# A language model block: the second attention loop in a new order, with fewer small steps

### What is the reference?

```python
h = embed(...)                                            # 64 x 128 x 192
h = h + attention_1(layernorm(h))
y = layernorm(h)                                          # h stays for the last sum
x = y + attention_2(layer_norm(y, ln1_g, ln1_b))          # 12 heads of 16
xn = layer_norm(x, ln2_g, ln2_b).reshape(B * N, C)
logits = xn @ gate_w                                      # 8 experts
top_logits, top_idx = top_k(logits, 2)
gates = softmax(top_logits)
moe = sum over both of gates * (gelu(xn @ w1[e] + b1[e]) @ w2[e] + b2[e])
return h + x + moe
```

### What was edited?

The second attention is rearranged, and three things beside it. The first scale of each sequence (three numbers per token from one variance) takes one addition of three columns, one power of three columns and one product, where there were two additions, a power of two columns and two products. The logits are no longer copied out of the bank before the two largest are looked for; the factor 1/64 moves into the exponential. Of the two gates only the first is calculated on VectorE, the exponential goes to the row itself, and the expert stage multiplies them; a row is 197 numbers long instead of 196. The cast of the slots stands apart from the scatter. Each engine's order of steps and their distances are new. The folds of the experts' first bias are done one chunk of 128 columns per turn, 48 turns, in place of one expert with six chunks per turn, 8 turns. The rows of the first two expert tiles are loaded at the end of the second stage, ahead of its barrier, into the memory of its weights.

```diff
-ROW = D + 4
+ROW = D + 5
...
@@ sync, end of the second stage
             table.pad_queues(sp, route, mix)
+            for u in range(4):
+                sp.wait_ge(queued[u], 8 * n_seq)
+            sp.wait_ge(table.padded[0], 16)
+            sp.wait_ge(table.padded[1], 16 * (N_EXP - 1))
+            sp.wait_ge(table.table_ready, 3)
+            sp.wait_ge(weights_ready, 1)
+            for j in range(2):
+                table.load_rows(sp, route, j, j)
             for e in range(mix.EARLY):
                 sp.wait_ge(mix.lo_ready, 3 * e + 3)
-                sp.wait_ge(mix.folded, N_EXP)
                 mix.load(sp, A, mix.STAGES + e)
@@ gpsimd
-                nc.gpsimd.tensor_scalar(spread[u % 2][:, 0:1], moments1[u % 2][:, 1:2], LN_EPS, None, ALU.add)
-                nc.gpsimd.tensor_scalar(spread[u % 2][:, 1:2], moments1[u % 2][:, 1:2], 1.0 + LN_EPS, LN_EPS * LN_EPS, ALU.mult, ALU.add)
-                nc.gpsimd.tensor_tensor(scale1[u % 2][:], spread[u % 2][:], both_pow[:], ALU.pow)
-                nc.gpsimd.tensor_tensor(back[u % 2][:], spread[u % 2][:, 1:2], scale1[u % 2][:, 1:2], ALU.mult)
-                nc.gpsimd.tensor_tensor(undo[u][:], back[u % 2][:], scale1[u % 2][:, 0:1], ALU.mult)
+                nc.gpsimd.tensor_scalar(spread[u % 2][:], offset[:], moments1[u % 2][:, 1:2], None, ALU.add)
+                nc.gpsimd.tensor_tensor(scale1[u % 2][:], spread[u % 2][:], powers[:], ALU.pow)
+                nc.gpsimd.tensor_tensor(undo[u][:], scale1[u % 2][:, 2:3], scale1[u % 2][:, 0:1], ALU.mult)
...
             def turn(run):
-                run(add_x1, 5)
                 run(first_scale, 0)
                 run(second_scale, 4)
+                run(take_slots, 7)
+                run(take_token, 7)
                 run(expert_numbers, 5)
-                run(gap_of, 5)
+                run(count_up, 7)
                 run(one_hot, 5)
                 run(places, 6)
                 run(either, 5)
+                run(add_x1, 4)
+                run(gap_of, 5)
                 run(enqueue, 7)
@@ scalar
-                nc.scalar.activation(e2[:], gap[:], ACT.Exp)
+                nc.scalar.activation(rows[u][:, SECOND], gap[:], ACT.Exp, scale=1.0 / W_SCALE)
...
             def turn(run):
-                run(v_high, 2)
-                run(second_exp, 6)
-                run(take_ot, 4)
-                run(take_xm, 5)
-                run(take_xt, 1)
-                run(exps, 2, 1, 1)
-                run(exps, 2, 0, 1)
-                run(exps, 2, 1, 0)
-                run(exps, 2, 0, 0)
+                run(pt_high, 2, 1)
                 run(counts, 6)
-                run(pt_high, 2, 1)
                 run(pt_high, 2, 0)
                 run(take_q, 1)
                 run(z_high, 0)
                 run(take_k, 1)
                 run(z2_high, 4)
+                run(v_high, 1)
+                run(second_exp, 6)
+                run(take_ot, 3)
+                run(take_xm, 4)
+                run(take_xt, 0)
+                run(exps, 1, 0, 1)
+                run(exps, 1, 1, 1)
+                run(exps, 1, 0, 0)
+                run(exps, 1, 1, 0)
@@ vector
-            def take_logits(t, u):
-                nc.vector.tensor_scalar(logits[:], bank_w[1][:, LOGITS], 1.0 / W_SCALE, None, ALU.mult)
+            logits = bank_w[1][:, LOGITS]
...
             def gates(t, u):
-                nc.vector.tensor_scalar(den[:], e2[:], 1.0, None, ALU.add)
-                nc.vector.reciprocal(first_gate[:], den[:])
-                nc.vector.tensor_tensor(rows[u][:, D + 2:D + 3], first_gate[:], e2[:], ALU.mult)
-                nc.vector.tensor_tensor(rows[u][:, D + 3:ROW], first_gate[:], rows[u][:, D + 2:D + 3], ALU.subtract)
+                nc.vector.reciprocal(rows[u][:, FIRST], den[:])
...
             def turn(run):
-                run(make_x1, 8)
-                run(take_logits, 9)
-                run(second_stats, 8)
-                run(largest, 9)
-                run(second_moments, 8)
-                run(largest_at, 9)
-                run(slots, 11)
-                run(gates, 10)
-                run(row_sums, 7)
-                run(make_z, 4)
-                run(normalise, 7)
-                run(make_z2, 8)
-                run(pt_low, 6, 1)
-                run(pt_low, 6, 0)
-                run(z_low, 4)
-                run(z2_low, 8)
-                run(v_low, 5)
-                run(minima, 5, 1)
-                run(first_moments, 2)
-                run(minima, 5, 0)
                 run(first_stats, 0)
+                run(first_moments, 0)
+                run(both, 8)
+                run(second_stats, 5)
+                run(second_moments, 5)
+                run(largest, 6)
+                run(row_sums, 4)
+                run(largest_at, 6)
+                run(make_z, 1)
+                run(normalise, 4)
+                run(gates, 8)
+                run(make_z2, 5)
+                run(pt_low, 3, 1)
+                run(pt_low, 3, 0)
+                run(z_low, 1)
+                run(z2_low, 5)
+                run(v_low, 2)
+                run(slots, 7)
+                run(minima, 2, 1)
+                run(minima, 2, 0)
+                run(make_x1, 4)
@@ tensor
             def turn(run):
+                run(weigh_values, 3, 0)
+                run(project, 1, 0)
+                run(weigh_values, 3, 1)
+                run(gate_logits, 5)
+                run(transpose_prob, 2, 1, 1)
+                run(transpose_prob, 2, 0, 1)
+                run(transpose_prob, 2, 0, 0)
+                run(count, 6)
+                run(transpose_prob, 2, 1, 0)
+                run(project, 1, 1)
                 run(project_v, 1)
+                run(fold, 3)
+                run(transpose_o, 3)
                 run(scores_all, 1)
                 run(transpose_z2, 4)
                 run(transpose_z, 0)
                 run(project_out, 3)
-                run(gate_logits, 4)
-                run(project, 0, 0)
-                run(weigh_values, 2, 1)
-                run(weigh_values, 2, 0)
-                run(transpose_prob, 1, 0, 1)
-                run(count, 5)
-                run(transpose_prob, 1, 1, 1)
-                run(transpose_prob, 1, 1, 0)
-                run(transpose_prob, 1, 0, 0)
-                run(fold, 2)
-                run(transpose_o, 2)
-                run(project, 0, 1)
@@ expert stage, vector
-                nc.vector.tensor_tensor(more[:], x[:, :, META + 3], is_first[:], ALU.mult)
+                nc.vector.tensor_tensor(more[:], x[:, :, META + 4], is_first[:], ALU.max)
-                nc.vector.tensor_tensor(gate[u][:], x[:, :, META + 2], more[:], ALU.add)
+                nc.vector.tensor_tensor(gate[u][:], x[:, :, META + 3], more[:], ALU.mult)
```

More of the change, by code:

```diff
@@ L144, in phases @@
         mix = Mixture(h_all, kept, sem)
-        table = TileTable(route.tiles, kept, sem)
+        table = TileTable(route.tiles, given.qk, kept, sem)
         with ExitStack() as ctx, phase_semaphores(nc) as own:
@@ L817, in second_attention @@
     moments1 = ring("u_moments1_", [P, 2], F32)
-    spread = ring("u_spread", [P, 2], F32)
-    scale1 = ring("u_scale1_", [P, 2], F32)
-    back = ring("u_back", [P, 1], F32)
+    spread = ring("u_spread", [P, 3], F32)
+    scale1 = ring("u_scale1_", [P, 3], F32)
     undo = ring("u_undo", [P, 1], F32, 4)
@@ L845, in second_attention @@
     tokens = sb("u_tokens", [P, n_seq], F32)
-    first_gate = sb("u_first_gate", [P, 1], F32)
-    logits = sb("u_logits", [P, N_EXP], F32)
     top = sb("u_top", [P, 8], F32)
     at = sb("u_at", [P, 8], U32)
-    atf = sb("u_atf", [P, 2], F32)
     gap = sb("u_gap", [P, 1], F32)
-    e2 = sb("u_e2", [P, 1], F32)
     den = sb("u_den", [P, 1], F32)
-    both_pow = sb("u_both_pow", [P, 2], F32)
+    offset = sb("u_offset", [P, 3], F32)
+    powers = sb("u_powers", [P, 3], F32)
     picked = ring("u_picked", [P, 2, N_EXP], F32)
@@ L869, in second_attention @@
     LOGITS = slice(2 * P, 2 * P + N_EXP)
+    NUMBERS, FIRST, SECOND = slice(D + 1, D + 3), slice(D + 3, D + 4), slice(D + 4, D + 5)
     COUNTS = slice(2 * P + 2 * N_EXP, 2 * P + 4 * N_EXP)
@@ L948, in second_attention @@
     AHEAD = 3
+    CONSTS = 6
     FOLD_AT = 3
@@ L978, in first_scale @@
             def first_scale(s, u):
[L980 to L989, removed]
+                waits_apart(pool, (consts_ready, CONSTS), (moments1_ready, s + 1), (z_ready, s - 1))
+                nc.gpsimd.tensor_scalar(spread[u % 2][:], offset[:], moments1[u % 2][:, 1:2], None, ALU.add).then_inc(spread_ready, 1)
+                pool.wait_ge(spread_ready, s + 1)
+                nc.gpsimd.tensor_tensor(scale1[u % 2][:], spread[u % 2][:], powers[:], ALU.pow).then_inc(scale1_ready, 1)
+                waits_apart(pool, (consts_ready, CONSTS), (scale1_ready, s + 1), (x1_ready, s - 3))
+                nc.gpsimd.tensor_tensor(undo[u][:], scale1[u % 2][:, 2:3], scale1[u % 2][:, 0:1], ALU.mult).then_inc(undo_ready, 1)
```

(115 more changed lines are left out.)

12 lines of the change are left out of this document (3 added, 9 removed).

### What does the profiler show before the change?

One profiled execution on the slowest core, in us unless ns is written; L12 is line 12 of the kernel. 1 busy time (PEld: TensorE's weight loads), 2 busy tenths in 40 slices (PEclk: granted clock), 3 DMA queues, 4 the chain that ended last, 5 costly groups with the idle time before them and its releaser, 6 DMA issues. The chain is left out here.

```text
span 1969.0 us, 75749 instructions
## 1 busy us (share of the span) xinstructions
PE 1770.8 (90%) x24428; PEld 1588.4 (81%) x24429; DVE 1442.6 (73%) x4139; ACT 1437.3 (73%) x4036; POOL 1047.8 (53%) x2080
## 2 busy tenths in 40 slices
PE   2999999999999998699988888889549999999992
PEld 2899999999999997489877777777448999999992
DVE  5788888888888886576899999999666555555551
ACT  2777777777777776466788888888567777777771
POOL 4444444444444441145677877778715555455552
PEclk8999999999999999689999999999769999999996
DMA  4111111111011100522010110101154434444345
GB/s 114 29 29 26 24 26 28 24 24 30 24 24 26 28 24 2 122 64 68 29 37 30 36 34 32 36 32 35 43 146 60 60 61 59 62 59 59 60 59 147
DMA packets 89776, 94.10 MB, mean 48 GB/s; under 512 B 21133, under 2 KB 80763, under 8 KB 89599
## 3 DMA queue, kind: packets, MB, share of 16 engines
q0 software_dynamic: 35808, 45.71, 12.9%
q1 hardware_dynamic: 53823, 44.21, 8.5%
q10 hardware_dynamic: 64, 3.15, 0.5%
HBM read 58.11 MB, written 41.20 MB: 50 GB/s over the span
## 5 line engine op out<-in xcount | busy, mean ns | idle before, releaser
L1867 POOL DMA_INDIRECT total<-y_out,dest x142 | 227.5, 1602 | 243.5 <-DVE y_out L1967 179.1
L1942 DVE TENSOR_TENSOR h_lo<-hf,h_hi 128x256 f16<-128x256 f32 x426 | 174.1, 423 | 159.1 <-ACT h_hi L1898 156.7
L1988 PE MATMUL banks<-c_xt,h_all 128*128 128x256 f16 x2130 | 281.1, 274 | 3.2 <-ACT hf L1904 2.1
L1904 ACT ACTIVATE hf<-banks,b 128x256 f32<-128x256 f32 x426 | 202.3, 475 | 99.2 <-DVE h_lo L1942 41.8
L404 ACT ACTIVATE prob<-banks,low 128x128 f32<-128x128 f32 x768 | 220.3, 382 | 36.0 <-DVE low L539 36.0
L1988 PEld LDWEIGHTS banks<-c_xt,h_all 128*128 x2130 | 204.8, 98 | 23.4 <-issue 4.1
L1988 PE MATMUL banks<-w_hi,h_hi 128*128 x852 | 210.2, 247 | 2.2 <-DVE h_lo L1942 1.2
L1988 PE MATMUL banks<-w_hi,h_lo 128*128 x852 | 209.8, 246 | 0.0
L1988 PE MATMUL banks<-w_lo,h_hi 128*128 x852 | 209.7, 246 | 0.0
L1120 ACT ACTIVATE u_prob<-banks,u_low 128x128 f32<-128x128 f32 x768 | 205.7, 414 | 0.3 <-DVE u_low L1265 0.3
L1041 POOL DMA_INDIRECT x_queue<-u_rows,u_slot_now x128 | 135.6, 1060 | 71.9 <-POOL u_slot_now L1037 41.2
(11 more groups left out here) (327 smaller groups left out, 6712.9 us busy)
## 6 DMA issues: line engine op xcount, KB each, us to landing
x_rows<-x_queue SPq DMA_DIRECT2D x71, 196.0 KB
total<-h_all SPq DMA_DIRECT2D x64, 96.0 KB, 1.6
raw_w<-in_L_ffn_w SPq DMA_DIRECT2D x8, 576.0 KB, 9.5
raw_w<-in_L_ffn_w SPq DMA_DIRECT2D x11, 384.0 KB, 6.8
raw_w<-in_L_ffn_w SPq DMA_DIRECT2D x22, 192.0 KB, 7.6
total<-y_out,dest POOLq DMA_INDIRECT x142, 3.5
x_queue<-u_rows,u_slot_now POOLq DMA_INDIRECT x128, 2.5
x_queue<-padding SPq DMA_DIRECT2D x8, 196.0 KB, 3.3
```

The lines of the kernel that those rows point to most:

```text
L1867: nc.gpsimd.indirect_dma_start(out=route.total, out_offset=bass.IndirectOffsetOnAxis(ap=dest[u][:, a:a + 1].bitcast(U32), axis=0), in_=y_o ...
L1904: nc.scalar.activation(hf[c][:], bank_h[(HC * u + c) % DEPTH][:, 0:TILE], ACT.Gelu, bias=mix.b1[:, bass.ds(expert[u] * HC + c, 1)], scale= ...
L1942: nc.vector.tensor_tensor(h_lo[c][:], hf[c][:], h_hi[c][:], ALU.subtract).then_inc(h_lo_ready, 1)
L1988: return nc.tensor.matmul(dst, lhsT, rhs, start=start, stop=stop, **k)
```

### How fast was the old version?

| what | before |
|---|---|
| time, median of 3 | 1976.53 us |
| the profiled execution: its time, its span | 1970.9 us, 1969.0 us |
| granted TensorE clock, mean over the span | 0.957 |
| busy: TensorE, VectorE, ScalarE, GpSimd | 1770.8, 1442.6, 1437.3, 1047.8 us |
| second attention with routing (main loop) | from about 840 to about 1425 us of the span |
| expert stage | from about 1444 us on |

### What did the forecast say?

No engine was full; a ring of waits through the engines, VectorE closest to its limit, set the turn. Shorter turns 21 us, early rows about 4 and chunked folds up to 2 sum to 27: 1950 us, between 1928 and 1972.

### What happened to the run time?

New time over old: 0.9762, so faster.

The changed kernel takes 1930.7 us (median of four runs, 1928.62 to 1932.16). The kernel before took 1978.18 us beside it, so the ratio is 0.9762 with a 95% interval of 0.9743 to 0.9782: faster by about 47 us.

The account below looks back on a forecast made before the run.

Parts of the forecast that it names:

- its largest term: Routing loop: the folds done in chunks, which the forecast priced at only up to 2 us.
- the two others: Shorter turns in the routing loop, 21 us, and first expert rows asked for before the barrier, about 4 us.
- 9.0 us for a turn: Loop over 64 sequences: each tile passes once per sequence, about every 9.0 us.
- Chunked folds run where TensorE waits anyway: up to 2 us: Routing loop: fold chunks fit into TensorE's waiting time, saving up to 2 us.
- The ordinary turn: Routing loop: fewer VectorE operations and moved slots let low parts start earlier, 0.35 us a turn over 60 turns, 21 us.
- the one I had named as a danger: Routing loop: new order adds a wait, such as scores behind folds; 0.2 us a turn more gives about 1988 us.
- The early rows: Behind the loop: first expert tiles' rows, asked for before the barrier, are there when TensorE needs them, about 4 us saved.
- the later barrier: Behind the loop: the barrier comes later because the same queue first waits for the padding; allowed for in about 4 us saved.

### Why the kernel became faster, and where the prediction was off

The forecast was 1950 us with a range of 1928 to 1972, faster by 27 us. Measured were 1930.7 us, 47 us faster. Side and range held, but not by the sum: its largest term was missing, the two others were at least twice too large, and that the range held was partly luck. The forecast also took 9.0 us for a turn; by the starts of the statistics it is 8.8.

**The main cause is the folds, which I had priced at up to 2 us.** Before, the bias of one expert was folded in one turn by six chunks of two one-column products in fp32 (24 matmul rows in the profile), 3.6 us of TensorE in one piece, in eight turns running. With that alone changed to one chunk per turn, the kernel took 1936.9 us where before took 1974.3, and its loop was 30.75 us shorter, of the 40.5 us by which the whole change shortens it; with that alone undone in the changed kernel the time went back to 1973.4 us, ratio 0.9991. With five of the six chunks left out and the loads of the weights kept, the old kernel took 1938.7 us, so the loads are not the cause. The step that failed was "Chunked folds run where TensorE waits anyway: up to 2 us". That is true of the chunks in the old order, and says nothing of what the folds in one piece had cost. TensorE had 0.9 us of idle time in a turn of 8.6, so a piece of 3.6 us had to lengthen it by some 2.7 us, by my estimate from these two. My window of 1100 to 1300 us, in the middle of the loop, held no fold: in the profile page's 40 slices, VectorE stood at 7 and 6 tenths and the clock at 8 and 9 in the two at the loop's start, with TensorE at 9, where the loop's middle has VectorE at 9 and TensorE at 8, and I did not read them.

**About a third of it went with the clock.** The nine long turns before took 109.0 us, about 30 more than nine ordinary ones. Fold turns at full clock took 11.3 or 11.4, 2.6 more than an ordinary one; eight such are 21 us, and the other 9 us are in the seven turns where the granted clock fell to 0.75 to 0.92 on average. With chunked folds it stayed at 1.00. This split is an estimate from the turns; no run changed the clock alone.

**The ordinary turn: right mechanism, part given back.** I had counted 0.35 us a turn, 21 us, for operations taken off VectorE ahead of the low parts (the second halves of the transposed probabilities, for which the next scores wait) and for the slots moved out of their way. With the fewer steps, chunked folds and the old order the turn fell from 8.8 to 8.5 us and the loop by 17.2 us against chunked folds alone. That is close to the count, but for part of its reasons only: the slots still stood ahead of the low parts there, and in the new order with the chunk well placed the loop was no shorter (529.9 us against 528.7). The new order then lost 7.5 us: the changed kernel's loop is 536.2 us. So the term measured 9.8 us, not 21. The wait that came in was the one I had named as a danger: scores standing behind a fold on TensorE. In the old order TensorE, done with the chunk, still had to wait for the attention's output or for the low parts, so the chunk cost next to nothing; in the new order it came between the low parts and the scores. Moving only the fold ahead of the second projection, where TensorE waited for the counts, took the loop to 529.9 us and the kernel to 1924.4.

**The early rows: about 1 us, not 4.** The rows did come ahead of the barrier. But the queue that loads them first waits for the padding and the scatters and only then issues two experts' weights, which the barrier waits for. It opened 18.5 us after the tile table was sent round, where it had been 12.0, so the wait for the rows became a wait for the barrier: 19.5 us of handover became 18.7. With the load put back behind the barrier it was 20.0. I had named the later barrier and priced it too low.

**Two microseconds behind the loop that I had not counted.** From the loop's last statistics to the broadcast of the tile table it took 19.7 to 19.9 us in the four kernels with the new order, and 17.2 to 17.9 us in the four with the old one. So the new order lengthens what is left to do there, by more than the early rows brought; which step does it was not looked into.

In the loops' lengths of the traces the terms are: folds in chunks -30.75, fewer steps -17.2, new order +7.5, together -40.5 us. This division holds for the parts added in that order: with whole folds kept, all the rest of the change left the loop at 579.6 us against 576.7 before, a gain of nothing. That the medians differ by 47 and the traces by 40 is because the traced run of before was a faster one of its kernel, whose times spread from 1969 to 1983 us. What spreads them stays open; the mean granted clock went from 0.964 to 0.953, and the slowest run had the lowest.

### What carries over to other kernels?

Before a loop is costed from a stretch in its middle, list the lengths of its turns: eight turns of 12.4 us among 8.8 us ones were worth more than every small operation in the other fifty. Work that an engine does once is to be cut into pieces smaller than the gap in which each stands, and put where that engine waits for another. A step that is moved into a gap of the old order has to be placed anew when the order changes, and a transfer that is asked for ahead of a barrier gains only what the barrier doesn't lose.

### What did the runs show of the hardware?

TensorE's clock fell to its lower level in the midst of uninterrupted work. These are windows of 1 us of the kernel before; the folds run from 905.78 to about 909.4 us, and the profile shows TensorE busy without a gap in all of them:

```profile
906.00:907.00 1.00, 1.00 (x8) 0.96 (x7) 1.00 (x3) 1.00 (x3) 0.92 (x5) 1.00 0.00 0
907.00:908.00 1.00, 1.00 (x8) 0.95 (x8) 1.00 (x2) 0.43 (x2) 0.32 (x3) 1.00 0.00 0
908.00:909.00 1.00, 1.00 (x8) 0.96 (x8) 0.41 (x2) 0.00 (x0) 0.90 (x1) 1.00 0.00 0
909.00:910.00 1.00, 1.00 (x12) 0.96 (x12) 0.00 (x0) 0.00 (x0) 0.70 (x2) 0.96 0.05 19
910.00:911.00 1.00, 1.00 (x13) 1.00 (x11) 0.00 (x0) 0.00 (x0) 0.97 (x2) 0.50 0.24 82
911.00:912.00 1.00, 1.00 (x10) 0.67 (x7) 0.00 (x0) 0.70 (x3) 0.84 (x4) 0.50 0.29 100
```

The 0.50 is the lower of the two levels, 1.2 GHz. The scores that follow took 1.57 us where they take 0.95 at full clock. In the changed kernel with whole folds the fall came inside the fold. Its timeline shows the time from one pair of fold matmuls to the next go from 0.31 to 0.52 us:

```profile
887.98 0.38 PE L1666 MATMUL banks<-u_norm,raw_w 128*128 128x1 f32 x2
888.29 0.38 PE L1667 MATMUL banks<-u_norm,raw_w 64*128 64x1 f32 x2
888.60 0.59 PE L1666 MATMUL banks<-u_norm,raw_w 128*128 128x1 f32 x2
889.12 0.58 PE L1667 MATMUL banks<-u_norm,raw_w 64*128 64x1 f32 x2
```

The Trainium skill, in "TensorE: Matmul & The Clock Gate" under "What's actually happening", puts the 1.2 GHz level down to an idle engine and the 2.4 GHz level to a busy one. By the profile's busy time this trace differs: it fell with the busy share at 1.00, behind a whole fold and two transposes in the one case and 2.4 us of a fold in the other, and the measurement decides. In these windows the weight loads were busy for some 0.95 us of each microsecond. What in them let it fall, no run here tells. The same 48 chunks in pieces of 0.6 us, with other matmuls between, left it at 1.00.
